# Output bias added by VectorE from PSUM, and one product with stationary activations for dt and B/C

**Profile.** One profiled execution on the slowest core, in us unless ns is written; L12 is line 12 of the kernel. 1 busy time (PEld: TensorE's weight loads), 2 busy tenths in 40 slices (PEclk: granted clock), 3 DMA queues, 4 the chain that ended last, 5 costly groups with the idle time before them and its releaser, 6 DMA issues.

```text
span 2940.8 us, 46415 instructions
## 1 busy us (share of the span) xinstructions
PE 2611.5 (89%) x16064; PEld 2203.8 (75%) x16064; DVE 2265.1 (77%) x2552; ACT 1839.7 (63%) x3968; POOL 2086.3 (71%) x1716
## 2 busy tenths in 40 slices
PE   2556677999999999999999999999999999989997
PEld 0135556887888888887878888888878887877786
DVE  7807888888888888888888888887888888888321
ACT  1337676667776666767676776676676767655221
POOL 6228786978778787868787877878686878776121
PEclk8866998999999999999999999999999999999998
DMA  5741212565665656556656566566566565556586
GB/s 212 264 154 50 62 49 98 200 211 193 222 204 202 215 206 209 205 201 210 210 188 219 205 206 215 201 212 208 199 213 209 187 214 204 203 176 218 201 314 230
DMA packets 163741, 573.60 MB, mean 195 GB/s; under 512 B 17458, under 2 KB 19891, under 8 KB 129716
## 3 DMA queue, kind: packets, MB, share of 16 engines
q1 hardware_dynamic: 163508, 570.64, 56.1%
HBM read 536.49 MB, written 34.08 MB: 194 GB/s over the span
## 4 chain that ended last, share of the span: by engine, by line
PE 60%; DVE 16%; ACT 7%; issue 4%; POOL 3%; DMA 2%; POOLq 0%; DVEq 0%; ACTq 0%; SPq 0%
PE pF L656 17%; PE hT L584 10%; PE pM L597 10%; PE pD L669 8%; DVE h L1012 8%; PE pM L638 7%; DVE acc L1023 5%; POOL dbx L1142 2%; PE decay L656 2%; DMA wug<-scratch_ug 1%; PE pM L612 1%; PE pM L606 1%; ACT L842 1%; PE hT L576 1%; PE pM L640 1%
## 5 line engine op out<-in xcount | busy, mean ns | idle before, releaser
L1012 DVE TENSOR_TENSOR_SCAN h<-decay,dbx 128x512 f32<-128x512 f32 x1024 | 1203.6, 1208 | 321.3 <-ACT decay L842 256.9
L1142 POOL TENSOR_TENSOR dbx<-u,bb 128x2048 f32<-128x2048 f32 (+1 forms) x272 | 1176.9, 4328 | 93.0 <-DVE h L1012 90.9
L842 ACT ACTIVATE decay<-delta,a_neg 128x255 f32<-128x255 f32 x2048 | 870.3, 467 | 201.9 <-DVE h L1012 195.2
L656 PE MATMUL pF<-fxT_hi,wug 128*128 128x256 f32 x3840 | 751.3, 289 | 5.7 <-DMA wug<-scratch_ug 3.6
L1023 DVE SCALAR_TENSOR_TENSOR acc<-hT,bcT,acc 128x1024 f32<-128x1024 f32 x480 | 607.7, 1266 | 93.6 <-PE hT L584 91.8
L584 PE MATMUL hT<-ident,h 128*128 128x128 f32 x4096 | 553.2, 279 | 127.0 <-DVE acc L1023 107.9
L584 PEld LDWEIGHTS hT<-ident,h 128*128 128x128 f32 x4096 | 480.8, 144 | 241.3 <-issue 156.8
L656 PEld LDWEIGHTS pF<-fxT_hi,wug 128*128 128x128 f32 x3840 | 617.1, 192 | 8.0 <-DMA wug<-scratch_ug 5.3
L656 PE MATMUL pF<-fxT_lo,wug 128*128 128x256 f32 x1920 | 544.3, 284 | 0.0
L597 PE MATMUL pM<-xnT,w_in 128*128 128x256 f32 x2048 | 493.6, 385 | 8.1 <-ACT hid L780 3.4
L597 PEld LDWEIGHTS pM<-xnT,w_in 128*128 128x128 f32 x2048 | 376.9, 194 | 53.4 <-ACT hid L780 5.4
(11 more groups left out here) (115 smaller groups left out, 2632.7 us busy)
## 6 DMA issues: line engine op xcount, KB each, us to landing
wug<-scratch_ug SPq DMA_DIRECT2D x256, 1024.0 KB, 4.8
wd<-scratch_wd SPq DMA_DIRECT2D x256, 512.0 KB, 4.0
w_in<-in_W_in SPq DMA_DIRECT2D x256, 256.0 KB, 2.9
bb<-scratch_bc SPq DMA_DIRECT2D x128, 256.0 KB, 4.9
scratch_ug<-split_hi SPq DMA_DIRECT2D x8, 1024.0 KB, 6.2
scratch_ug<-split_lo SPq DMA_DIRECT2D x8, 1024.0 KB, 6.8
xb<-in_hidden_states SPq DMA_DIRECT2D x16, 512.0 KB, 5.0
xr<-in_hidden_states SPq DMA_DIRECT2D x16, 512.0 KB, 5.4
```

Source lines behind the costliest of these rows:

```text
L656: mm = pe.matmul(gate_up_bank(no)[:, which, :], wug[no % 2][:, 2 * which + a, kt, :], fxT[b][:, kt, :], start=(kt == 0 and i == 0), stop=( ...
L842: e = act.activation(da[q % 2][:, i, 1:], delta[c % 2][:, dt, 1:], ACT.Exp, scale=a_neg[:, dt, n:n + 1])
L1012: dve.tensor_tensor_scan(row(h[n % 2][:, tiles, :]), row(da[q % 2][:, :, :]), row(dbx[n % 2][:, tiles, :]), 0.0, ALU.mult, ALU.add).then_i ...
L1142: pool.tensor_tensor(dbx[n % 2][:, tiles, :], u[:, tiles, :], rows, ALU.mult).then_inc(done if restarts(c) else prod_done, 1)
```

**Timings so far.**

- time, median of 3: 2938.16 us (2936.92 to 2941.3)
- profiled execution: time, span: 2942.68 us, 2940.8 us
- TensorE matmul busy: 2611.5 us (89%)
- VectorE busy: 2265.1 us (77%)
- ScalarE busy: 1839.7 us (63%)
- GpSimd busy: 2086.3 us (71%)
- chain that ended last: PE 60%, DVE 16%, ACT 7%, issue 4%, POOL 3%, DMA 2%

**Task.**

```python
xproj = conv_out @ W_x                       # 1024 -> 128 + 16 + 16
dt_in, Bm, Cm = jnp.split(xproj, [DT_RANK, DT_RANK + N_], axis=-1)
delta = jax.nn.softplus(dt_in @ W_dt + b_dt)
A = -jnp.exp(a_log)
y = _selective_scan(conv_out, delta, Bm, Cm, A)
y = y + conv_out * d_param
y = y * jax.nn.silu(gate)
return y @ W_out + b_out                     # then a layer norm and the residual
```

**Patch.** The bias of the out projection was a ninth matmul of each half chunk (`ones` x `b_out`), and ScalarE copied the sum out of PSUM. Now `b_out` is loaded across all partitions and VectorE adds it while it reads `pM` into `ob`, in slots 12 and 16. The dt input was made with W_x stationary and 256 tokens streaming (8 matmuls), and the B/C rows with the tokens stationary and 32 columns streaming (16 matmuls). Now the tokens are stationary for both and 160 columns stream (16 matmuls, in slots 20 to 22); the dt rows are then transposed too (two transposes), and both halves of B/C in one transpose instead of two.

```diff
@@ -243,8 +243,7 @@
         d_skip = sb("d_skip", [P, DT])
-        b_out = sb("b_out", [1, DM])
-        ones = sb("ones", [1, P])
+        b_out = sb("b_out", [P, DM])
         a_neg = sb("a_neg", [P, DT, NST])
...
@@ -263,9 +262,10 @@
         u = sb("u", [P, DT, T])
+        dt_rows = sb("dt_rows", [P, TB, DTR])
         dtin = sb("dtin", [P, T])
         bc = sb("bc", [TB * 2 * NST, P])
-        bcT = [sb(f"bcT{i}", [P, P // (2 * NST), 2 * NST]) for i in range(2)]
+        bcT = [sb(f"bcT{i}", [P, TB, 2 * NST]) for i in range(2)]
         NBG = 2
...
@@ -383,18 +383,18 @@
                   4: (2, range(0, 2)), 5: (2, range(2, 8)), 6: (3, range(0, 2)), 7: (3, range(2, 8))}
-        PE_OUT = {8: range(0, 1), 9: range(1, 4), 10: range(4, 5), 11: range(5, 9), 12: range(9, 10), 13: range(10, 13),
-                  14: range(13, 14), 15: range(14, 18)}
+        PE_OUT = {8: range(0, 1), 9: range(1, 4), 10: range(4, 5), 11: range(5, 8), 12: range(8, 9), 13: range(9, 12),
+                  14: range(12, 13), 15: range(13, 16)}
         PE_GATE = {16: (0, range(0, 2)), 17: (0, range(2, 8)), 18: (1, range(0, 2)), 19: (1, range(2, 8)),
                    28: (2, range(0, 2)), 29: (2, range(2, 8)), 30: (3, range(0, 2)), 31: (3, range(2, 8))}
-        PE_XPROJ = {20: range(0, 2), 21: range(2, 8)}
+        PE_XPROJ = {20: range(0, 4), 21: range(4, 12), 22: range(12, 16)}
         PE_DT = {24: 0, 25: 1, 26: 2, 27: 3}
...
         ACT_TAPS = {8: 0, 9: 1, 10: 2, 12: 3, 13: 4, 14: 5, 15: 6, 16: 7}
-        ACT_OUT = {12: 0, 16: 1}
+        DVE_OUT = {12: 0, 16: 1}
         ACT_GATE = {18: 0, 20: 1, 30: 2}
...
@@ -598,25 +598,22 @@
-            def x_proj(j, tiles):
-                for dt in tiles:
-                    if dt == 0:
-                        begin_m(("dtin", j, 0))
+            def x_proj(j, steps):
+                for i in steps:
+                    tb, dt = divmod(i, DT)
+                    if i == 0:
+                        begin_m(("rows", j, 0))
                         pe.wait_ge(conv_done, j + 1)
-                    pe.matmul(pM[:, 0, :], w_x[:, dt, 0:DTR], conv[j % 2][:, dt, :], start=(dt == 0), stop=(dt == DT - 1))
-
-            def bc_proj(j):
-
+                    mm = pe.matmul(pM[:, tb, 0:DTR + 2 * NST], conv[j % 2][:, dt, tb * P:(tb + 1) * P], w_x[:, dt, :],
+                                   start=(dt == 0), stop=(dt == DT - 1))
+                    if i == TB * DT - 1:
+                        mm.then_inc(m_filled, 1)
+
+            def turn_rows(j):
+                begin_m(("turn", j, 0))
+                pe.transpose(pM[0:TB * 2 * NST, 1, 0:P], bcT[j % 2][:, :, :].rearrange("p a n -> p (a n)"), ident[:, :])
                 for tb in range(TB):
-                    for dt in range(DT):
-                        mm = pe.matmul(pM[:, 1, tb * 2 * NST:(tb + 1) * 2 * NST], conv[j % 2][:, dt, tb * P:(tb + 1) * P],
-                                       w_x[:, dt, DTR:], start=(dt == 0), stop=(dt == DT - 1))
-                mm.then_inc(m_filled, 1)
-
-            def turn_bc(j):
-                begin_m(("bc", j, 0))
-                for tb in range(TB):
-                    mm = pe.transpose(pM[:, tb, 0:P], bcT[j % 2][:, :, :].rearrange("p a n -> p (a n)"), ident[:, :])
+                    mm = pe.transpose(pM[:, 0, tb * P:(tb + 1) * P], dt_rows[:, tb, :], ident[:, :])
                 mm.then_inc(m_filled, 1)
...
@@ -628,16 +625,15 @@
                 for i in steps:
-                    tb, dt = divmod(i, DT + 1)
+                    tb, dt = divmod(i, DT)
                     if dt == 0:
...
                     o = pM[:, :, :].rearrange("p a t -> p (a t)")
-                    if dt < DT:
-                        pe.matmul(o, gate[:, dt, tb * P:(tb + 1) * P], w_out[:, dt, :], start=(dt == 0), stop=False)
-                    else:
-                        pe.matmul(o, ones[:, :], b_out[:, :], start=False, stop=True).then_inc(m_filled, 1)
+                    mm = pe.matmul(o, gate[:, dt, tb * P:(tb + 1) * P], w_out[:, dt, :], start=(dt == 0), stop=(dt == DT - 1))
+                    if dt == DT - 1:
+                        mm.then_inc(m_filled, 1)
...
@@ -710,8 +706,6 @@
                     up_gate(ff, UG_SLOT[k])
-                if front is not None and k == 22:
-                    bc_proj(front)
                 if front is not None and k in PE_HID:
...
@@ -798,19 +791,16 @@
             def x_proj(j):
-                full(("dtin", j, 0))
-                act.activation(dtin[:, :], pM[:, 0, :], ACT.Copy)
-                act.activation(bcT[j % 2][:, 0:TB, :], pM[:, 1, 0:TB * 2 * NST].rearrange("p (a n) -> p a n", a=TB),
-                               ACT.Copy).then_inc(m_evac, 1)
-
-            def turn_bc(j):
+                full(("rows", j, 0))
+                act.activation(dt_rows[:, :, :], pM[:, :, 0:DTR], ACT.Copy)
+                act.activation(bcT[j % 2][:, :, :], pM[:, :, DTR:DTR + 2 * NST], ACT.Copy).then_inc(m_evac, 1)
+
+            def turn_rows(j):
                 if j:
                     act.wait_ge(bc_stored, 16 * TB * j)
-                full(("bc", j, 0))
-                for tb in range(TB):
-                    rows = slice(tb * 2 * NST, (tb + 1) * 2 * NST)
-                    e = act.activation(bc[rows, :], pM[rows, tb, 0:P], ACT.Copy)
-                e.then_inc(m_evac, 1)
+                full(("turn", j, 0))
+                act.activation(bc[:, :], pM[0:TB * 2 * NST, 1, 0:P], ACT.Copy)
+                act.activation(dtin[:, :], pM[:, 0, :], ACT.Copy).then_inc(m_evac, 1)
...
@@ -854,15 +844,6 @@
                 act.activation(gate[:, :, :], gate[:, :, :], ACT.Silu).then_inc(gate_done, 1)
-
-            def out_evac(j, tb):
-                if tb == 0 and j:
-                    act.wait_ge(fx_turned, j)
-                full(("out", j, tb))
-                act.wait_ge(o_evac, TB * j + tb)
-                act.activation(ob[:, tb, :], pM[:, :, :].rearrange("p a t -> p (a t)"), ACT.Copy).then_inc(o_evac, 1)
-                act.wait_ge(o_evac, TB * j + tb + 1)
-                act.sem_inc(m_evac, 1)
...
@@ -987,8 +966,16 @@
+            def out_evac(j, tb):
+                if tb == 0:
+                    dve.wait_ge(loaded_late, 16 * (NLATE + 1))
+                    if j:
+                        dve.wait_ge(fx_turned, j)
+                dve.wait_ge(m_filled, M_NO["out", j, tb] + 1)
+                dve.tensor_tensor(ob[:, tb, :], pM[:, :, :].rearrange("p a t -> p (a t)"), b_out[:, :], ALU.add).then_inc(m_evac, 1)
+
             def o_stats(j, tb):
-                dve.wait_ge(o_evac, TB * j + tb + 1)
+                dve.wait_ge(m_evac, M_NO["out", j, tb] + 1)
                 dve.bn_stats(stats["o"][:, tb, :], ob[:, tb, :]).then_inc(stats_done["o"], 1)
...
@@ -1071,13 +1058,15 @@
                     add_h(back, NST - 1, tb)
+                if back is not None and k in DVE_OUT:
+                    out_evac(back, DVE_OUT[k])
                 if k == 1 and fold is not None:
...
             def front0():
-                dve.wait_ge(setup_p, 4)
+                dve.wait_ge(setup_p, 2)
                 for t in da:
```

More of the change, by code:

```diff
@@ L298, in fused_block @@
         xn_done = sem("xn_done"); fn_done = sem("fn_done"); on_done = sem("on_done"); zn_done = sem("zn_done")
-        o_evac = sem("o_evac"); z_evac = sem("z_evac"); x2_done = sem("x2_done"); z_added = sem("z_added")
+        z_evac = sem("z_evac"); x2_done = sem("x2_done"); z_added = sem("z_added")
         da_zeroed = sem("da_zeroed"); halo_done = sem("halo_done")
@@ L312, in fused_block @@
         p_hi = sem("p_hi"); p_lo = sem("p_lo"); down_mm = sem("down_mm")
-        NLOAD, NLATE = 8, 4
+        NLOAD, NLATE = 8, 3
         sp_passed, dve_passed, pool_passed = (sem(f"{e}_passed") for e in ("sp", "dve", "pool"))
@@ L324, in fused_block @@
         M_AFTER_FRONT = [("hid", i) for i in range(4)]
-        M_DELTA = [("dtin", 0), ("bc", 0)] + [("dt", i) for i in range(4)]
+        M_DELTA = [("rows", 0), ("turn", 0)] + [("dt", i) for i in range(4)]
         M_SEQ = [(kind, 0, i) for kind, i in M_AFTER_FRONT + M_DELTA]
@@ L440, in store_bc @@
             def store_bc(j):
-                wait_first(sp, m_evac, M_NO["bc", j, 0] + 1, sp_passed)
+                wait_first(sp, m_evac, M_NO["turn", j, 0] + 1, sp_passed)
                 for tb in range(TB):
@@ L474, in front0 @@
                 for dst, src in ((w_x[:, :, :], W["W_x"].rearrange("(k p) n -> p k n", p=P)), (w_dt[:, :], W["W_dt"]),
-                                 (b_out[:, :], W["b_out"].rearrange("(a n) -> a n", a=1)), (ones[:, :], W["ones"])):
+                                 (b_out[:, :], W["b_out"].rearrange("(a n) -> a n", a=1).broadcast_to([P, DM]))):
                     sp.dma_start(dst, src).then_inc(loaded_late, 16)
@@ L728, in slot @@
                     if k == 23:
-                        turn_bc(front)
+                        turn_rows(front)
                     if k in PE_DT:
@@ L738, in front0 @@
```

(13 more changed lines are left out.)

**Forecast.** TensorE was taken to bound most slots; 2.5 - 0.6 + 2.0 = 3.9 us a chunk over some 13 chunks gave 51 us, plus 2 to 3 us in the first: likeliest 2885 us, range 2864 to 2914.

**Effect.** Run time went down by 2.5%.

| | before | after |
|---|---|---|
| time, median | 2939.73 us (2936.92 to 2944.1, 4 runs) | 2868.99 us (2862.8 to 2872.03, 4 runs) |
| ratio, 95% interval | | 0.9747 [0.973, 0.9764] |
| span of the profiled execution | 2940.8 us | 2861.0 us |

What follows compares the result with a forecast made beforehand.

Steps and rivals of the forecast that it cites:

- The bias product: In the output-projection slots, the bias product's fifth step goes away twice a chunk: 2 x 1.25 = 2.5 us of path saved.
- VectorE's copies: Slots 12 and 16: a 0.69 us copy overruns VectorE's 9.45 us window by 0.3 us each time, giving back 0.6 us.
- the strongest rival: VectorE's 32 new copies (22 us) all land on a path VectorE sets, ending near 2952 us; slower had chance 0.05.
- The dt and B/C product: Nearly all in slot 22: wider instructions save TensorE 2.6 us a chunk; 2.0 us counted, clock effect included.
- This cut: Slots 22 and 23: VectorE's moments of x then bind, so only 2 us of the product and clock savings count.
- The clock: Behind the narrow products the granted clock is 0.86, not 1.00; if kept up, the next down projection is about 1 us shorter.
- The count of chunks and the ends: Some 13 of 16 chunks run against TensorE, giving 51 us; the serial first chunk adds 2 to 3 us.

**Why the prediction was right, and where its sum was off.**

**The direction and the range held.** The forecast was 2885 us (2864 to 2914), measured were 2869, near the lower end of the range. It expected 53 us and 71 came. The cause it named is the one measured: TensorE sets the pace of the slots the change touches, and taking work off TensorE's list shortens a chunk by about 5 us. Of the 160.7 us of a steady chunk (2 to 14) the change takes 4.9, half from the bias, half from the dt and B/C product. Dropping the bias product alone made the kernel 34 us faster (2909.69 us), making only the one product of 160 columns made it 39 us faster (2905.02 us), and their ratios multiply to 0.9757, where the whole change has 0.9747 [0.973, 0.9764].

**The bias product: 2.5 us a chunk, right.** The forecast read it off two stretches, 10.70 us with it and 9.45 without. After, all pairs of slots of the out projection take 9.45 us, and with the product taken out alone a chunk took 158.2 instead of 160.7 us. Reading the two windows was better than pricing the instruction: the chain gives the product itself only 1.05 us, and the next down projection was 0.20 us longer behind it.

**VectorE's copies: the forecast gave back 0.6 us a chunk, and nothing was given back.** This step failed. It added 0.69 us to a window in which VectorE was already busy 9.07 of 9.45 us and called the overrun a cost. With the copy moved to VectorE and the bias product kept, the kernel took 2942.64 us against 2943.7, ratio 1.0002 [0.9987, 1.0017], though each copy took its 0.68 us. The window was cut where TensorE's cycle begins, and the copy does not fall into it: it lies ahead of that cycle, in the window before, in which VectorE had been busy 8.44 of 10.70 us. With the copy moved, the two windows held 9.38 of 10.70 and 8.74 of 9.46 us, and the 1.57 us that VectorE had idled ahead of the next scan, until ScalarE was ready, shrank to 0.49. Without the bias product the four windows of the out projection hold 7.11, 9.27, 8.73 and 8.50 us of VectorE work in 9.45 us each: it fits, and TensorE stays busy throughout. The copies cost nothing there either, as the whole change took as much off a chunk (4.9 us) as the bias product taken away without them (2.5) and the one product (2.4) together. That also settles the strongest rival, that VectorE's copies would set the path: they did not. The other candidate for the gain, ScalarE freed of its copies, is out too, as the same run took them away and gained nothing.

**The dt and B/C product: 2.0 us forecast, 2.46 measured.** The mechanism was right and the size low. TensorE's part of it was priced well: 0.144 us for a 160-column instruction, measured 0.15. Before, the 32-column instructions took 0.114 us each and so cost nearly as much as one of 128 columns. That the price goes by the instruction with its weight load, and not by the columns, is shown by cutting the new product in two: same columns and same slots, twice the instructions and loads, and 64 instructions took 7.56 us instead of 4.84, a chunk 158.3 us instead of 155.8, the kernel 2906.39 us. That it is the load, and not some other price of every instruction, is argued only: the loads fill the same time (3.65 us beside 3.74 for 32), but no run changed the loads without the instructions. The Trainium skill says, in "TensorE: Matmul & The Clock Gate", section "LDWEIGHTS (loading the stationary operand)", that a load takes its number of columns divided by 1.2 in nanoseconds; as an estimate from that page, 128 columns take 107 ns, and the traces, with 114 to 118 ns an instruction, agree. The forecast reckoned 2.6 us off TensorE's list and about 1 us of clock beside them, and cut this to 2.0, because VectorE's moments (mean and variance) of x would bind in slots 22 and 23. This cut was too large. They did bind: after the change the chain runs there through VectorE's scans, accumulations and moments, 9.13 us with hardly a gap from one pair of slots to the next, and the pair takes 9.12 us where it took 11.58. But this left nearly all of the saving: TensorE needs about 7.45 - 4.84 = 2.6 us less, about 0.1 goes to the third transpose, and 2.46 came. TensorE has no idle time in these slots either, so the two engines are close to level there.

**The clock: forecast as up to 1 us in every chunk, found in two chunks of thirteen.** The stretch that was read, with a granted clock of 0.86 around the end of the narrow products, was an exception. In the steady part before has two such falls, which lengthened their chunks to 161.0 and 161.6 us, about 1 us in all; with the bias product alone taken out there were six, worth 6 us together. In the three kernels without 32 of the 32-column instructions in a row there was none. So, as far as one trace of each kernel shows it, the wider product does keep the clock up: against before that was worth about 1 us, but beside the bias product taken away it spared some 6.

**The count of chunks and the ends.** The forecast took 13 chunks at 3.9 us, 51 us, and 2 to 3 us for the first. The thirteen steady chunks gave 67.3 us: 4.9 in ten of them, 6.6 in the first, 5.2 and 5.8 in the two with the falls. The ends were under-counted: 6.0 us ahead of the first scan, 3.3 in chunk 15, 4.2 behind its last scan, less 1.0 in chunks 0 and 1. Ahead of the first scan, at half the clock until about 202 us, TensorE's product takes 7.10 us where the two took 5.21 and 3.65. The granted clock, back at full rate in both traces from then on, stayed there until 213.0 us instead of 208.9, so that the four dt products took 1.13, 1.13, 1.13 and 1.76 us instead of 2.07 or 2.08 each. With the one product alone only the first of the four was so short, so this part may be luck of the execution. 1.4 us of the 6.0 stood in the trace before the change acts and is not its doing. In chunks 0 and 1, where the feed-forward is not yet running, VectorE has more to do than TensorE (busy 120 of 135 us in a window there, TensorE 95), and nothing was gained there.

**What to carry to other kernels.**

Price a change to one engine's list by comparing two otherwise equal stretches of the trace, one with the piece and one without; it holds the neighbours' cost as well. Before charging a second engine for what it takes over, sum its work over the whole run of neighbouring slots, not over one window cut by the other engine's rhythm. A float32 matmul of 32 moving columns was paid here at the price of one of 128: rather than run it by itself, make a product that uses the same stationary tile wider by its columns.

**What the runs showed of the hardware.**

A float32 instruction of 32 moving columns took 0.114 us in a row of 32, of 128 and 32 mixed 0.118, of 160 columns 0.15, of 256 0.23. And the granted clock of TensorE fell to half at the end of 32 narrow instructions in a row, though the engine had no idle time by the profile: in 2 of 13 steady chunks before, in 6 of 13 without the bias product, in 2 of 13 with the copy moved; in none with the 160-column product, whole or cut. Why it falls in some chunks and not in others is open; nothing was tried on it.
